# Attention of a macaron block: probabilities times values, one head at a time against two heads in one product of 512 columns

## The diff under test

The transposed probabilities and the outputs of two neighbouring heads lie side by side in one buffer each. In odd steps TensorE multiplies the values with both heads' probabilities, 512 columns, and fills all of `ps_o`; in even steps it makes no such product. In even steps ScalarE and VectorE evict the 512 columns at once, and in odd steps they evict nothing of `ps_o`. In odd steps both engines take the eviction of the transposed probabilities of head `c + 2` first, since the product at the end of the same step reads it; in even steps it stays where it was.

```diff
--- before.py
+++ after.py
@@ -1785,8 +1785,8 @@
         vals = [halves(f"vals{u}", [P, J, KV * DH]) for u in range(2)]
         qt = [halves(f"qt{n}", [P, S]) for n in range(2)]
         prob = [m.sb(f"prob{n}", [P, J, S]) for n in range(2)]
-        prob_t = [halves(f"prob_t{n}", [P, J, S]) for n in range(2)]
-        ot = [halves(f"ot{n}", [P, S]) for n in range(2)]
+        prob_t = halves("prob_t", [P, J, 2, S])
+        ot = halves("ot", [P, 2, S])
         neg_max = [m.sb(f"neg_max{n}", [P, J]) for n in range(2)]
         row_sum = [m.sb(f"row_sum{n}", [P, J]) for n in range(2)]
         row_rec = [m.sb(f"row_rec{n}", [P, J]) for n in range(2)]
@@ -2004,22 +2004,22 @@
                 def values(i, c):
                     k, u, h = TWO * i + c, c // H % 2, c % H
                     g = h // GROUP
-                    pe.wait_ge(pt_ready, at(k + 1))
-                    pe.wait_ge(o_ready, at(k))
+                    pe.wait_ge(pt_ready, at(k + 2))
+                    pe.wait_ge(o_ready, at(k // 2))
                     if h == 0:
                         pe.wait_ge(v_ready, at(J * (2 * i + c // H + 1)))
                     for t in range(J):
-                        mm = split_product(pe, ps_o[:, 0:S], [v[:, t, g * DH:(g + 1) * DH] for v in vals[u]],
-                                           [x[:, t, :] for x in prob_t[c % 2]], t == 0, t == J - 1)
+                        mm = split_product(pe, ps_o[:, :], [v[:, t, g * DH:(g + 1) * DH] for v in vals[u]],
+                                           [x[:, t, :, :].rearrange("p n s -> p (n s)") for x in prob_t], t == 0, t == J - 1)
                     mm.then_inc(o_psum, 1)
 
                 def outputs(i, c):
                     k, h = TWO * i + c, c % H
-                    pe.wait_ge(o_ready, at(k + 1))
+                    pe.wait_ge(o_ready, at(k // 2 + 1))
                     if h == 0:
                         pe.wait_ge(x_added, at(2 * i + c // H))
                     for j in range(J):
-                        left = [x[:, j * P:(j + 1) * P] for x in ot[c % 2]]
+                        left = [x[:, c % 2, j * P:(j + 1) * P] for x in ot]
                         right = [w[:, h, :] for w in W["wo"]]
 
                         for n, (l, r) in enumerate(((left[1], right[0]), (left[0], right[1]), (left[0], right[0]))):
@@ -2047,7 +2047,7 @@
                         mm.then_inc(next_psum, 1)
                     if exists(i, c):
                         outputs(i, c)
-                    if exists(i, c + 1):
+                    if c % 2 and exists(i, c + 1):
                         values(i, c + 1)
 
                 for h in range(KEYS, H):
@@ -2107,8 +2107,8 @@
                 def transposed(i, c):
                     k = TWO * i + c
                     act.wait_ge(pt_psum, at(k + 1))
-                    act.wait_ge(o_psum, at(k - 1))
-                    act.activation(prob_t[c % 2][0][:, :, :], ps_pt[c % 2][:, :, :], ACT.Copy).then_inc(pt_hi, 1)
+                    act.wait_ge(o_psum, at(k // 2))
+                    act.activation(prob_t[0][:, :, c % 2, :], ps_pt[c % 2][:, :, :], ACT.Copy).then_inc(pt_hi, 1)
 
                 def normalised(i, c):
 
@@ -2118,17 +2118,20 @@
 
                 def outputs(i, c):
                     k = TWO * i + c
-                    act.wait_ge(o_psum, at(k + 1))
-                    act.wait_ge(y_psum, at(k - 1))
-
-                    act.activation(ot[c % 2][0][:, :], ps_o[:, 0:S], ACT.Identity, bias=bias(H + KV, c % H // GROUP)).then_inc(o_hi, 1)
+                    act.wait_ge(o_psum, at(k // 2 + 1))
+                    act.wait_ge(y_psum, at(k))
+
+                    act.activation(ot[0][:, :, :].rearrange("p n s -> p (n s)"), ps_o[:, :], ACT.Identity,
+                                   bias=bias(H + KV, c % H // GROUP)).then_inc(o_hi, 1)
 
                 def step(i, c):
-                    if exists(i, c):
+                    if c % 2 == 0 and exists(i, c):
                         outputs(i, c)
+                    if c % 2 and exists(i, c + 2):
+                        transposed(i, c + 2)
                     if exists(i, c + 3):
                         exponentials(i, c + 3)
-                    if exists(i, c + 2):
+                    if c % 2 == 0 and exists(i, c + 2):
                         transposed(i, c + 2)
                     if exists(i, c + 5):
                         queries(i, c + 5)
@@ -2206,8 +2209,8 @@
                 def transposed(i, c):
                     k = TWO * i + c
                     dve.wait_ge(pt_hi, at(k + 1))
-                    dve.tensor_tensor(prob_t[c % 2][1][:, :, :], ps_pt[c % 2][:, :, :],
-                                      prob_t[c % 2][0][:, :, :].bitcast(F32), ALU.subtract).then_inc(pt_ready, 1)
+                    dve.tensor_tensor(prob_t[1][:, :, c % 2, :], ps_pt[c % 2][:, :, :],
+                                      prob_t[0][:, :, c % 2, :].bitcast(F32), ALU.subtract).then_inc(pt_ready, 1)
 
                 def queries(i, c):
                     k = TWO * i + c
@@ -2226,9 +2229,10 @@
 
                 def outputs(i, c):
                     k = TWO * i + c
-                    dve.wait_ge(o_hi, at(k + 1))
-                    dve.scalar_tensor_tensor(out=ot[c % 2][1][:, :], in0=ps_o[:, 0:S], scalar=bias(H + KV, c % H // GROUP),
-                                             in1=ot[c % 2][0][:, :].bitcast(F32), op0=ALU.add,
+                    dve.wait_ge(o_hi, at(k // 2 + 1))
+                    dve.scalar_tensor_tensor(out=ot[1][:, :, :].rearrange("p n s -> p (n s)"), in0=ps_o[:, :],
+                                             scalar=bias(H + KV, c % H // GROUP),
+                                             in1=ot[0][:, :, :].rearrange("p n s -> p (n s)").bitcast(F32), op0=ALU.add,
                                              op1=ALU.subtract).then_inc(o_ready, 1)
 
                 def add(b):
```

## The computation

```python
B, S, D = (8, 256, 256); H, DH, KV = 16, 128, 4; G = H // KV
Q = (x @ Wq + bq).reshape(b, s, KV, G, DH)
K = (x @ Wk + bk).reshape(b, s, KV, DH)
V = (x @ Wv + bv).reshape(b, s, KV, DH)
scores = jnp.einsum('bqkgd,bpkd->bkgqp', Q, K) * scale
attn = jax.nn.softmax(scores, axis=-1)
out = jnp.einsum('bkgqp,bpkd->bqkgd', attn, V)
out = out.reshape(b, s, H * DH)
return out @ Wo + bo
```

## The kernel as it stood

| what | before |
|---|---|
| median of 3 runs | 837.32 us (835.8 to 839.14) |
| the profiled execution, its time | 840.84 us |
| its span | 839.1 us |
| TensorE matmul busy | 781.0 us, 93% |
| VectorE busy | 601.2 us, 72% |
| ScalarE busy | 520.2 us, 62% |
| GpSimd busy | 345.4 us, 41% |
| mean granted TensorE clock | 0.986 |
| first and last product with the values, start | 202.6 us, 689.6 us |

### Profiler output for the unedited kernel

The page is one execution under the profiler, slowest core; times in us unless marked ns, Lnnn a source line. Parts: engine busy times, 40 slices in busy tenths (PEclk is TensorE's granted clock), DMA queues, the critical chain, the costliest instruction groups (busy, mean ns, idle before and its releaser), DMA issues. The chain is left out here.

```text
span 839.1 us, 19615 instructions
## 1 busy us (share of the span) xinstructions
PE 781.0 (93%) x6713; PEld 736.0 (88%) x6713; DVE 601.2 (72%) x1589; ACT 520.2 (62%) x1410; POOL 345.4 (41%) x479
## 2 busy tenths in 40 slices
PE   2997899977999999999999999999999989999895
PEld 1896778977999999999999999999999978988794
DVE  5675443566887888888888888888878864545478
ACT  3552454325877977977877877877877863245330
POOL 3677751427630364364364364454104004326500
PEclk9999999999999999999999999999999998999998
DMA  8670698535930011011000000100000009945392
GB/s 289 222 272 7 197 342 278 182 95 172 348 106 1 21 33 54 20 32 48 26 27 31 27 26 22 33 20 17 2 1 10 2 1 293 322 123 168 101 397 102
DMA packets 86195, 93.85 MB, mean 112 GB/s; under 512 B 6824, under 2 KB 78634, under 8 KB 85906
## 3 DMA queue, kind: packets, MB, share of 16 engines
q1 hardware_dynamic: 76688, 72.30, 26.4%
q0 software_dynamic: 9216, 20.17, 7.4%
q10 hardware_dynamic: 194, 0.14, 0.1%
HBM read 63.84 MB, written 38.34 MB: 122 GB/s over the span
## 5 line engine op out<-in xcount | busy, mean ns | idle before, releaser
L2103 ACT ACTIVATE attn_prob<-attn_ps_s,attn_neg_max 128x256 f32<-128x256 f32 x256 | 118.8, 472 | 24.5 <-DVE attn_neg_max L2204 24.0
L425 POOL DMA_INDIRECT slot_x<-all_route_xn,all_scatter_at x64 | 63.2, 988 | 114.6 <-DVE all_route_xn L416 96.9
L2124 ACT ACTIVATE attn_ot_hi<-attn_ps_o,all_bias 128x256 fp32r<-128x256 f32 x128 | 60.6, 474 | 64.3 <-PE attn_ps_o L62 63.5
L2209 DVE TENSOR_TENSOR attn_prob_t_lo<-attn_ps_pt,attn_prob_t_hi 128x512 fp32r<-128x512 f32 x128 | 87.3, 682 | 0.6 <-ACT attn_prob_t_hi L2111 0.5
L2204 DVE TENSOR_REDUCE attn_neg_max<-attn_ps_s 128x2 f32<-128x512 f32 x128 | 86.9, 679 | 0.0
L2230 DVE SCALAR_TENSOR_TENSOR attn_ot_lo<-attn_ps_o,all_bias,attn_ot_hi 128x256 fp32r<-128x256 f32 x128 | 61.3, 479 | 26.7 <-ACT attn_ot_hi L2124 25.7
L2000 PE MATMUL attn_ps_pt<-all_ident,attn_prob 128*128 128x128 f32 x512 | 77.2, 273 | 3.4 <-DVE attn_prob L2225 2.7
L2026 PE MATMUL attn_ps_y<-all_wo_hi,attn_ot_lo 128*128 128x256 f32 x256 | 75.7, 296 | 3.1 <-DVE attn_ot_lo L2230 3.0
L2111 ACT ACTIVATE attn_prob_t_hi<-attn_ps_pt 128x512 fp32r<-128x512 f32 x128 | 76.8, 600 | 0.4 <-PE attn_ps_pt L2000 0.4
L60 PE MATMUL attn_ps_s<-attn_keys_hi,attn_qt_lo 128*128 128x256 f32 x256 | 72.5, 283 | 0.0
L61 PE MATMUL attn_ps_o<-attn_prob_t_lo,attn_vals_hi 128*128 128x256 f32 x256 | 72.4, 283 | 0.0
(11 more groups left out here) (382 smaller groups left out, 2612.3 us busy)
## 6 DMA issues: line engine op xcount, KB each, us to landing
routed<-all_zeros SPq DMA_DIRECT2D x4, 2048.0 KB, 18.4
experts_weights<-routed SPq DMA_DIRECT2D x8, 1024.0 KB, 13.1
slot_x<-all_zeros SPq DMA_DIRECT2D x2, 2144.0 KB, 15.0
experts_slot_in<-slot_x SPq DMA_DIRECT2D x16, 268.0 KB, 2.8
ffn_weights<-in_L_ffn_Wg SPq DMA_DIRECT2D x16, 256.0 KB, 3.8
ffn_weights<-in_L_ffn_Wu SPq DMA_DIRECT2D x16, 256.0 KB, 4.4
ffn_weights<-in_L_ffn_Wd SPq DMA_DIRECT2D x16, 256.0 KB, 5.2
slot_y<-ffn_slot_out SPq DMA_DIRECT2D x16, 256.0 KB, 5.5
```

Source lines behind the costliest of these rows:

```text
L425: pool.indirect_dma_start(self.W["slot_x"], bass.IndirectOffsetOnAxis(ap=self.scatter_at[n][:, jk:jk + 1], axis=0), self.columns.xn[n][:, ...
L2103: op = act.activation(prob[c % 2][:, j, :], ps_s[c % 2][:, j, :], ACT.Exp, bias=neg_max[c % 2][:, j:j + 1], accum_out=row_sum[c % 2][:, j: ...
L2209: dve.tensor_tensor(prob_t[c % 2][1][:, :, :], ps_pt[c % 2][:, :, :], prob_t[c % 2][0][:, :, :].bitcast(F32), ALU.subtract).then_inc(pt_re ...
```

## Timing with the edit

The kernel now needs 3.9% more time.

The kernel with the change takes 872.02 us (median; 867.95 to 873.06), against 837.41 us before in the same runs: a ratio of 1.0393, with a 95% interval from 1.037 to 1.0416. It is slower by about 34.6 us. The profiled execution took 873.06 us, its span is 871.3 us.

The account below looks back on a forecast made before the run. TensorE was taken to bound the attention, busy 59.65 of 60 us. The sum was 837.3 - 3 (wide product) + 3 (slow first matmul) + 23 (even-step stalls) = about 861 us, with a range from 846 to 878 us.

Parts of the forecast that it names:

- cheaper evictions buy nothing by themselves: Attention, ScalarE: two evictions of 0.47 us become one of about 0.60, with no gain since TensorE bounds the attention.
- TensorE's own gain of 0.05 us a pair: Product with the values: 1.39 us for 512 columns against 1.44 for two heads, saving 3 us in 64 pairs.
- A slow first matmul in each wide product: Wide product on TensorE: first matmul has 0.34 us to the next instead of 0.23; up to 7 us, taken as 3.
- A stall of 0.75 us in even steps without other work: Even steps: ScalarE's list takes 3.21 us, TensorE's work 2.49; 2.9 us a batch, 23 us in eight.
- gives nothing back: Odd step: has the whole product, longer by about 0.7 us, and recovers none of the even step's stall.
- left VectorE to the range: VectorE's steps with routing may stall TensorE longer; not in the sum, covered only by the range 846 to 878 us.
- The strongest way to the other side: Attention: ScalarE and VectorE, relieved by some 0.3 us a pair, hide the short step; about 830 us, faster given 0.07.

## Looking back

### Why the prediction was right, and which terms were mis-sized

**The cause.** The change makes the kernel slower by 34.6 us because it leaves TensorE an even step of 2.6 us of work and an odd one of 4.0 us, while the lists of ScalarE and VectorE in the even step start with the eviction of the product just finished and take about 3 us to the probabilities that TensorE needs for its next step. The shortest even steps that these lists allow are 2.9 us with the evictions of 256 columns and 3.14 us with the wide one. With the two output products put into the even step, so that TensorE's steps are even again, 12 us of loss were left. With the wide evictions moved behind the exponentials on ScalarE and behind the normalisation on VectorE, and all else kept, 8 us were left. And the kernel before lost 16 us when one of its output products was moved a step, which makes the same uneven steps and nothing else of the change.

**That cheaper evictions buy nothing by themselves: right.** They save 16.6 us on ScalarE and 13.3 us on VectorE in all, and the kernel is slower. More: on this path the wide eviction costs. Splitting it in two, which makes ScalarE's list 0.15 us and VectorE's 0.28 us longer per pair, cost 17 us. A wide one in place of a narrow one makes ScalarE's list 0.21 us longer and VectorE's 0.48 us. The even steps of the changed kernel took 28.58 us a batch, those of the kernel before with one output product moved 26.64; over eight batches that is an estimate of 15.5 us for the wide eviction, with the reordered odd lists in it. With the 16 us of uneven steps alone it gives about 31.5 of the 34.6 us.

**TensorE's own gain of 0.05 us a pair: in line with the trace.** The product of 512 columns takes 1.39 us (465.15 to 466.54 us in the trace after) for 1.44 before. As a difference of times it was not resolved: two products of 256 columns in place of the wide one came out 3 us slower, with intervals that overlap.

**A slow first matmul in each wide product, put at 3 us: wrong, it is nothing.** It starts 0.23 us before the next, like the others (465.15 and 465.38). The 0.34 us that was read before the change belongs to the place of the values' preparation, not to the width; what makes it there was not tried.

**A stall of 0.75 us in even steps without other work, 23 us in all: the total held, in part by luck.** Over the middle batches the even steps are 28.58 us a batch; those of before without the 0.72 us of product each would be 31.21 - 8 x 0.72 = 25.45 us. That is 3.1 us a batch, where 2.9 were forecast (the stalls that the forecast names add up to 2.8), and 24.4 us over all eight batches. But the even step in which no engine's list before the probabilities carries more than the attention (c % 16 = 2) stalled by 0.54 us, with ScalarE's list 0.21 us longer than before where 0.13 was put. The step with 14 lost 0.76 us, because VectorE's list, with eight short routing instructions in it, ended 0.2 us behind ScalarE's. The other even steps were off too: the one with 0 lost 1.1 us (forecast 0.75), with 4 nothing (0.4), with 6 lost 0.4 (0.15) and with 12 lost 0.5 (nothing). In step 0 TensorE waited for VectorE's addition (2.7 us in all) and then for the probabilities behind it, in step 12 for the routing's ranks (2.2 us in all). So ScalarE's list alone does not give these stalls; errors on both sides cancelled.

**That the odd step "gives nothing back", and so adds nothing: this is the term that was mis-sized.** Odd steps took 38.59 us a batch, where 31.05 + 8 x 0.67 = 36.41 would hold the longer product: 2.2 us a batch more, and 13.7 us over all eight (nothing in the first, 0.6 us in the last), which the sum had at zero. Most of it is the low queries: in the odd steps with 5, 7 and 15 TensorE's queries started 0.85 us after the transposes and not 0.35 (the step with 1 had that stall before the change too). Over the attention these later starts make 9.9 us. They wait for VectorE's low half of the queries, which stands in VectorE's even list behind the wide low half, the normalisation and the transposed probabilities. The prediction followed ScalarE's list alone and left VectorE to the range. Another 3 us are two stretches at a granted clock of 0.50, in which the step with 1 took 6.0 us for 4.5; what brought the clock down is not shown. With the wide evictions moved back on VectorE too, the waits for low queries and these stretches were gone and odd steps fell to 35.78 us.

**The strongest way to the other side, relieved engines that run ahead and hide the short step, did not come about**, for a reason to be seen in the trace: the 16.6 us that ScalarE saves it spends idle in front of the eviction (80.4 us before it in all, 64.3 before the change), because the list's first item is the newest product. It could run ahead only when that item was moved back, and then nearly all of it was hidden. The rival was right as a mechanism for another order of the lists.

**The sum.** Forecast 861 us (its terms add up to 860.3), measured 872 us: -3 for the product held, +3 for its first matmul was 0, +23 for the even steps was 24.4, and the odd steps, put at nothing, took 13.7. From 837.4 us that makes about 872.5.

### What to carry to other kernels

When work of two iterations is merged into one of two alternating steps, look at each step by itself: the average load did not change, but the short step is bounded by the other engines' lists, and the long one gave nothing back here. Ask what each list's first item waits for; an eviction of the product that has just been issued pins the whole list to it, and work that does not need it belongs in front. If the order is changed on one engine, the engine that works on the same bank behind it has to be changed as well, or it waits in its place: here ScalarE's list changed alone cost 23 us more, and both lists changed gained 27, some 3 of them from the clock. And read what an item adds to a list from the distance of starts, and step by step: neighbouring instructions overlap, and a total can come out right from steps that were each wrong.

### What the runs showed of the hardware

An eviction with bias out of PSUM took ScalarE 0.473 us for 256 columns and 0.687 us for 512: 0.84 ns a column and 0.26 us besides, by the difference of the two. Back to back, the next instruction started 0.37 us after the narrow and 0.58 us after the wide one, so neighbours overlap by about 0.1 us. The Trainium skill (ScalarE: Activation LUTs, Rules for kernel authors) states about 0.3 us per instruction with a bias pointer and about 0.83 ns an element; the trace agrees on the second and is a little below the first. The 512-column copy of the transposed probabilities takes 0.600 us, 0.087 less than the eviction with bias; the forecast had put the wide eviction at about 0.60. On VectorE the 512 columns with bias took 0.751 us, while the low half of the transposed probabilities, also 512 columns but with no bias operand, took 0.684. TensorE's granted clock was 0.50 in two stretches of some 3 us in the attention after the change, each 1.5 us dear. The traces of the three faster variants (both output products in the even step, the kernel before with one moved, the wide evictions later on both engines) have no such stretch there.
